# The label term of a graph block: from a TensorE product to one VectorE operation and a GpSimd addition, with a new order on every engine

### What is the reference?

```python
# x: (64, 128, 256), adj: (64, 128, 128) int32
h = jnp.maximum(_layernorm(x, axis=-1), 0.0)
mask = (adj > 0) | jnp.eye(N, dtype=bool)[None]
h = jax.nn.elu(gat_layer(h, mask, W1, att_src1, att_dst1, b1, concat=True))   # 4 heads of 128
h = gat_layer(h, mask, W2, att_src2, att_dst2, b2, concat=False)              # 1 head of 256
x = x + h
h = jnp.maximum(_layernorm(x, axis=-1), 0.0)
out = h + jnp.einsum('bni,doi->bno', h, weights)          # two directions, 256 x 256 each
out = out + jnp.take(bias, adj, axis=0).sum(axis=2)       # the label term
x = x + out
```

### What does the change do?

The two columns of counts, the label rows and their matmul go away. VectorE makes `labels_of` = n0 * `label_step` + `label_base` for each graph, GpSimd adds it to `x` once the second layer norm has read `x`, and `residual2` waits for that. ScalarE's copy into `lhs2` now waits for the second scores instead of for the convolution. The lists of all four compute engines are put in another order, with other lags for many steps.

```diff
--- before.py
+++ after.py
@@ -124,7 +124,8 @@
         ident_r = sb("ident_r", [128, 128], F32R)
         ident_bf = sb("ident_bf", [128, 128], BF16)
         off_diag = sb("off_diag", [128, 128], BF16)
-        label_rows = sb("label_rows", [128, D], F32R)
+        label_step = sb("label_step", [128, D])
+        label_base = sb("label_base", [128, D])
         row_marks = sb("row_marks", [128, H + 3])
         lost_marks = sb("lost_marks", [128, H])
         minus_half = sb("minus_half", [128, 2])
@@ -150,9 +151,7 @@
         att2_bc = stage(2, D)
         w1_att = stage(2, KD * HF)
         w2_att = stage(2, KH * D)
-        lab = stage(2, D)[0:1]
-        lab_f = stage(2, D)[0:1]
-        lab_parts = stage(4, D)[0:1].bitcast(F32R)
+        lab = stage(2, D)
         assert staged[0] >= (AHEAD + 1) * 2 * D
         w1_scores = sb("w1_scores", [128, 2, KD * H])
         w2_scores = sb("w2_scores", [128, 2, KH])
@@ -197,6 +196,7 @@
         P2 = two("P2", [128, 128])
         PT2 = two("PT2", [128, 128])
         h2n = two("h2n", [128, D])
+        labels_of = two("labels_of", [128, D])
         h2T_hi = two("h2T_hi", [128, KD, 128], F32R)
         h2T_lo = two("h2T_lo", [128, KD, 128], F32R)
         bn1 = sb("bn1", [128, TURN, 6])
@@ -220,10 +220,10 @@
         s_adj = [sem(f"adj_dma{j}") for j in range(2)]
         s_src1 = [sem(f"src1_dma{j}") for j in range(2)]
         s_src2 = [sem(f"src2_dma{j}") for j in range(2)]
-        s_w1dma, s_w2dma, s_w3dma, s_labdma, s_labrow = (sem(n) for n in ("w1dma", "w2dma", "w3dma", "labdma", "labrow"))
+        s_w1dma, s_w2dma, s_w3dma, s_labdma = (sem(n) for n in ("w1dma", "w2dma", "w3dma", "labdma"))
         s_ident, s_consts, s_prep, s_w3T, s_w3ready, s_w1ready, s_w2ready = (
             sem(n) for n in ("ident", "consts", "prep", "w3T", "w3ready", "w1ready", "w2ready"))
-        s_one, s_labparts = sem("one_row"), sem("label_parts")
+        s_one, s_lterm, s_xlab = sem("one_row"), sem("label_term"), sem("x_labelled")
         s_rowsdma, s_spread, s_b1 = sem("rowsdma"), sem("rows_spread"), sem("b1_known")
         s_b1dma, s_b1spread = sem("b1dma"), sem("b1_spread")
         s_w1hi, s_w1lo, s_w2hi, s_w2lo = (sem(n) for n in ("w1hi", "w1lo", "w2hi", "w2lo"))
@@ -236,7 +236,7 @@
             sem(n) for n in ("R1", "rows1_sb", "z1", "extra1", "max1", "exp1", "rsum1_done", "P1_done"))
         s_PT, s_PT1, s_attn1, s_E, s_elu_a, s_h1, s_h1hi, s_h1lo = (
             sem(n) for n in ("PT", "PT1_sb", "attn1", "elu_exp", "elu_a", "h1_done", "h1hi", "h1lo"))
-        s_xl2, s_ab2hi, s_n0col, s_ab2, s_xl2sb = sem("xl2"), sem("ab2hi"), sem("n0col"), sem("ab2_done"), sem("xl2_sb")
+        s_xl2, s_ab2hi, s_ab2, s_xl2sb = sem("xl2"), sem("ab2hi"), sem("ab2_done"), sem("xl2_sb")
         s_R2, s_rows2, s_z2, s_sc2, s_max2, s_exp2, s_rsum2, s_P2 = (
             sem(n) for n in ("R2", "rows2_sb", "z2", "extra2", "max2", "exp2", "rsum2_done", "P2_done"))
         s_P2T, s_PT2, s_attn2, s_x2, s_bn2, s_mv2, s_rs2a, s_rs2, s_h2n = (
@@ -369,6 +369,11 @@
                 pool.wait_ge(s_hn, g + 1)
                 pool.tensor_tensor(of_graph(x_all, g, D), of_graph(x_all, g, D), b2_bc[:, :], ALU.add).then_inc(s_xb, 1)
 
+            def add_labels(g, p):
+                pool.wait_ge(s_h2n, g + 1)
+                pool.wait_ge(s_lterm, g + 1)
+                pool.tensor_tensor(of_graph(x_all, g, D), of_graph(x_all, g, D), labels_of[p][:, :], ALU.add).then_inc(s_xlab, 1)
+
             def low_w1(g, p):
                 if not first(g):
                     return
@@ -382,7 +387,7 @@
                 pool.tensor_tensor(w2_lo[:, :, 0:D], w2_f[:, :, :], w2_hi[:, :, 0:D].bitcast(F32),
                                    ALU.subtract).then_inc(s_w2lo, 1)
 
-            pipeline(pool, [(inverse_std1, -3), (low_w1, -2), (mask_off_diagonal, -2), (add_bias2, 1), (low_w2, -1), (inverse_std2, 4), (normalise1, 0), (normalise2, 3), (split_h1, 1)])
+            pipeline(pool, [(add_bias2, 0), (inverse_std1, -4), (mask_off_diagonal, -3), (low_w2, -2), (inverse_std2, 3), (normalise2, 2), (normalise1, -1), (add_labels, 4), (split_h1, 0), (low_w1, -2)])
 
         @block.scalar
         def _(act):
@@ -396,16 +401,7 @@
             act.dma_start(b2_bc[:, :], b2.unsqueeze(0).broadcast_to([128, D])).then_inc(s_w2dma, 16)
             for j in range(2):
                 act.dma_start(w3_f[:, j, :, :], W3[j].rearrange("(k o) i -> o k i", o=128)).then_inc(s_w3dma, 16)
-            act.dma_start(lab[:, :, :], label_bias[0:2, :].unsqueeze(0)).then_inc(s_labdma, 16)
-
-            def place_label_rows(g, p):
-                if not first(g):
-                    return
-                act.wait_ge(s_consts, 1)
-                act.wait_ge(s_labparts, 1)
-                for j in range(2):
-                    act.dma_start(label_rows[LO * j:LO * j + 2, :].bitcast(F32),
-                                  lab_parts[:, 2 * j:2 * j + 2, :].bitcast(F32)).then_inc(s_labrow, 16)
+            act.dma_start(lab[:, :, :], label_bias[0:2, :].unsqueeze(0).broadcast_to([128, 2, D])).then_inc(s_labdma, 16)
 
             def no_edges(g, p):
                 if p % 2 == 0:
@@ -455,7 +451,7 @@
             def score_rows2(g, p):
                 act.wait_ge(s_R2, g + 1)
                 if after(g, 4):
-                    act.wait_ge(s_fin, g - 3)
+                    act.wait_ge(s_z2, g - 3)
                 act.activation(lhs2[p][0:ROWS, :], pC[p][0:ROWS, 0:128], ACT.Copy).then_inc(s_rows2, 1)
 
             def extra2(g, p):
@@ -512,7 +508,7 @@
                 act.wait_ge(s_w2dma, 64)
                 act.activation(w2_hi[:, :, 0:D], w2_f[:, :, :], ACT.Copy).then_inc(s_w2hi, 1)
 
-            pipeline(act, [(high_w1, -4), (copy_b1, -4), (exp1, 1), (relu_h, -1), (elu_exp, 2), (score_rows2, 3), (exp2, 4), (no_edges, -4), (score_rows1, -1), (high_w2, -2), (high_h1, 2), (extra1, 0), (copy_PT2, 4), (features2, 3), (copy_PT1, 1), (place_label_rows, 4), (relu_h2, 5), (extra2, 3)])
+            pipeline(act, [(features2, 4), (relu_h2, 6), (copy_PT1, 2), (extra2, 4), (exp1, 1), (relu_h, -1), (exp2, 4), (high_w1, -5), (high_w2, -2), (elu_exp, 2), (score_rows1, -1), (copy_b1, -3), (score_rows2, 3), (copy_PT2, 4), (high_h1, 2), (extra1, 0), (no_edges, -4)])
 
         @block.vector
         def _(dve):
@@ -527,8 +523,7 @@
                 dve.memset(ab2[p][:, :].bitcast(F32), 0.0)
             dve.memset(w1_att_cols[:, :, :, :].bitcast(F32), 0.0)
             dve.memset(one_row[:, :], 1.0).then_inc(s_one, 1)
-            dve.memset(minus_ones[:, :], -1.0)
-            dve.memset(label_rows[:, :].bitcast(F32), 0.0).then_inc(s_consts, 1)
+            dve.memset(minus_ones[:, :], -1.0).then_inc(s_consts, 1)
 
             dve.wait_ge(s_ident, 6)
             dve.tensor_copy(ident_r[:, :], ident[:, :])
@@ -621,11 +616,15 @@
                 if not first(g):
                     return
                 dve.wait_ge(s_labdma, 16)
-                dve.tensor_tensor(lab_f[:, 1, :], lab[:, 0, :], lab[:, 1, :], ALU.subtract)
-                link(dve.tensor_scalar(lab_f[:, 0, :], lab[:, 1, :], float(N), None, ALU.mult))
-                link(dve.tensor_copy(lab_parts[:, 0:2, :], lab_f[:, :, :]))
-                dve.tensor_tensor(lab_parts[:, 2:4, :], lab_f[:, :, :], lab_parts[:, 0:2, :].bitcast(F32),
-                                  ALU.subtract).then_inc(s_labparts, 1)
+                link(dve.tensor_tensor(label_step[:, :], lab[:, 0, :], lab[:, 1, :], ALU.subtract))
+                link(dve.tensor_scalar(label_base[:, :], lab[:, 1, :], float(N), None, ALU.mult))
+
+            def label_term(g, p):
+                dve.wait_ge(s_n0, g + 1)
+                if after(g, 2):
+                    dve.wait_ge(s_xlab, g - 1)
+                dve.scalar_tensor_tensor(labels_of[p][:, :], label_step[:, :], of_graph(n0_all, g, 1), label_base[:, :],
+                                         ALU.mult, ALU.add).then_inc(s_lterm, 1)
 
             def split_w3(g, p):
                 if not first(g):
@@ -756,13 +755,6 @@
                     dve.wait_ge(s_R2, g - 1)
                 dve.tensor_copy(ab2[p][:, 2:LO + 3:LO], pY[:, D:C2]).then_inc(s_ab2hi, 1)
 
-            def zero_counts(g, p):
-                dve.wait_ge(s_n0, g + 1)
-                if after(g, 2):
-                    dve.wait_ge(s_R2, g - 1)
-                dve.tensor_reduce(ab2[p][:, 1:LO + 2:LO], of_graph(n0_all, g, 1).broadcast_to([128, 2]).unsqueeze(2), AX.X,
-                                  ALU.max).then_inc(s_n0col, 1)
-
             def low_scores2(g, p):
                 dve.wait_ge(s_ab2hi, g + 1)
                 dve.tensor_tensor(ab2[p][:, 3:LO + 4:LO], pY[:, D:C2], ab2[p][:, 2:LO + 3:LO].bitcast(F32),
@@ -795,10 +787,10 @@
 
             def residual2(g, p):
                 dve.wait_ge(s_fin, g + 1)
-                dve.wait_ge(s_h2n, g + 1)
+                dve.wait_ge(s_xlab, g + 1)
```

(10 more changed lines are left out.)

### What does the profiler show before the change?

How to read it: one execution, slowest core, us unless ns; L and a number is a source line. 1 busy time by engine, 2 the same in 40 slices (tenths; PEclk the granted TensorE clock), 3 DMA queues, 4 the chain that set the end, 5 groups by cost and what they waited for, 6 DMA issues and landing times.

```text
span 498.2 us, 14971 instructions
## 1 busy us (share of the span) xinstructions
PE 471.5 (95%) x3428; PEld 423.6 (85%) x3428; DVE 433.4 (87%) x1885; ACT 399.8 (80%) x1476; POOL 324.8 (65%) x492
## 2 busy tenths in 40 slices
PE   4588999999999999999999999999999999999875
PEld 1366899999999999999999999999999999999853
DVE  6987898889989998999989998999989999898654
ACT  3258888888888888888888888888888888888831
POOL 3435776676766776677767766777666766776631
PEclk9999999999999999999999999999999999999996
DMA  7111111111011111111111111110111111000001
GB/s 210 45 33 34 36 56 33 56 55 57 23 54 54 54 40 46 54 54 42 34 53 54 54 33 53 54 54 30 46 54 54 54 33 53 22 24 25 21 23 42
DMA packets 29146, 23.70 MB, mean 48 GB/s; under 512 B 1976, under 2 KB 28860, under 8 KB 29120
## 3 DMA queue, kind: packets, MB, share of 16 engines
q1 hardware_dynamic: 27328, 21.44, 14.0%
q10 hardware_dynamic: 1792, 1.98, 1.5%
HBM read 14.56 MB, written 8.39 MB: 46 GB/s over the span
## 4 chain that ended last, share of the span: by engine, by line
PE 84%; issue 3%; DVE 1%; POOL 1%; ACT 1%; ACTq 0%; POOLq 0%; DVEq 0%
PE pA L913 11%; PE pY L925 6%; PE pX L886 6%; PE pY L926 6%; PE pY L927 6%; PE pX L887 6%; PE pX L888 6%; PE pC L950 5%; PE pA L906 5%; PE pF L969 3%; PE pF L970 3%; PE pF L971 3%; PE pH L958 3%; PE pZ L898 3%; PE pZ L895 3%
## 5 line engine op out<-in xcount | busy, mean ns | idle before, releaser
L437 ACT ACTIVATE L<-L,nmax 128x128 f32<-128x128 f32 x256 | 99.1, 391 | 5.0 <-DVE nmax L739 3.6
L331 POOL TENSOR_TENSOR h_lo<-h,h_hi 128x512 fp32r<-128x512 f32 x64 | 82.2, 1284 | 20.8 <-ACT h_hi L488 20.5
L347 POOL TENSOR_TENSOR P<-L,rsum 128x512 f32<-128x512 f32 x64 | 66.6, 1041 | 38.8 <-DVE rsum L745 38.7
L925 PE MATMUL pY<-w_hi,h_hi 128*128 128x258 f32 x256 | 76.2, 297 | 1.4 <-POOL h_lo L331 1.4
L926 PE MATMUL pY<-w_lo,h_hi 128*128 128x258 f32 x256 | 72.6, 284 | 0.0
L927 PE MATMUL pY<-w_hi,h_lo 128*128 128x258 f32 x256 | 72.2, 282 | 0.0
L453 ACT ACTIVATE elu_e<-pA,minus_ones 128x512 f32<-128x512 f32 x64 | 44.0, 688 | 32.0 <-PE pA L913 32.0
L913 PE MATMUL pA<-PT,xl 128*128 128x128 f32 x512 | 67.7, 275 | 0.0
L751 DVE SCALAR_TENSOR_TENSOR h<-elu_e,pA 128x512 f32<-128x512 f32 x64 | 44.0, 688 | 22.7 <-ACT elu_e L453 20.0
L913 PEld LDWEIGHTS pA<-PT,xl 128*128 128x128 f32 x512 | 62.2, 192 | 0.1
L739 DVE CUSTOM_DVE_ANT_0 L<-pZ,L 128x128 f32<-128x128 f32 x256 | 58.8, 286 | 3.1 <-ACT L L432 3.0
(11 more groups left out here) (154 smaller groups left out, 1601.4 us busy)
## 6 DMA issues: line engine op xcount, KB each, us to landing
x_all<-in_x SPq DMA_DIRECT2D x32, 256.0 KB, 2.8
out<-x_all SPq DMA_DIRECT2D x32, 256.0 KB, 2.2
adj_all<-in_adj SPq DMA_DIRECT2D x32, 128.0 KB, 2.5
x_all<-in_L_gnn_W ACTq DMA_DIRECT2D x2, 512.0 KB, 6.8
rhs<-lhs SPq DMA_DIRECT2D x64, 6.0 KB
rhs<-lhs SPq DMA_DIRECT2D x64, 1.0 KB
x_all<-in_L_gnn_weights ACTq DMA_DIRECT2D x2, 256.0 KB, 7.9
x_all<-in_L_gnn_att_src ACTq DMA_DIRECT2D x1, 128.0 KB, 7.0
```

Of the source, the lines that this page charges most:

```text
L331: pool.tensor_tensor(h1_lo[p][:, :, :].rearrange("p a b -> p (a b)"), h1[p][:, :], h1_hi[p][:, :, :].rearrange("p a b -> p (a b)").bitcast ...
L347: pool.tensor_tensor(P1[p][:, :, :], L1[p][:, :, :], rsum1[p][:, :].unsqueeze(2).broadcast_to([128, H, 128]), ALU.mult).then_inc(s_P1, 1)
L437: last = act.activation(L1[p][:, h, :], L1[p][:, h, :], ACT.Exp, bias=nmax1[p][:, h:h + 1], scale=-1.0, accum_out=sum1[p][:, h:h + 1])
L925: pe.matmul(pY[:, 0:C2], h1_hi[p][:, k, :], w2_hi[:, k, :], start=(k == 0), stop=False)
```

### How long did it take before?

| | before |
|---|---|
| median of 3 runs | 499.34 us (498.61 to 500.34) |
| span of the profiled execution | 498.2 us |
| TensorE matmuls, busy | 471.5 us (95%), 3428 instructions |
| TensorE weight loads, busy | 423.6 us (85%) |
| VectorE, busy | 433.4 us (87%), 1885 instructions |
| ScalarE, busy | 399.8 us (80%), 1476 instructions |
| GpSimd, busy | 324.8 us (65%), 492 instructions |
| the chain that ended last | TensorE 84% of the span |

### Faster or slower?

Slower: a run takes 11.7% more time than it did.

| | before | after |
|---|---|---|
| median | 499.68 us (4 runs) | 558.18 us (557.29 to 559.46, 4 runs) |
| ratio to before | | 1.117 (95% interval 1.1145 to 1.1196) |
| span of the profiled execution | 498.2 us | 557.3 us |
| mean distance of the same step from graph to graph, graphs 16 to 52 | 7.04 us | 8.00 us |

The kernel became 58.5 us slower. It is a loss of the steady state: the period grew by 0.96 us, and 0.96 x 60 = 58 us.

A forecast was written before the change was run, and what follows sets the result against it. TensorE was taken to bound the loop: 499.3 - 7.7 (label products) = 491.6 us, plus 1 us for VectorE's small slack gives 492.6 us, between 489.5 and 498.5.

The forecast's parts named there:

- TensorE bounds the loop, and a label product is worth 0.12 us: Loop, 140 to 440 us: TensorE busy every microsecond; removing the label product saves 64 x 0.12 = 7.7 us.
- VectorE's new operation costs 0.25 us more than what it replaces: VectorE swaps a 155 ns reduction for a 128x256 operation: about 0.25 us more a graph, off the critical path.
- VectorE is left with 6.65 us of work in a period of 6.91 us: VectorE's loop load: 0.91 x 7.03 + 0.25 = 6.65 us, slack 0.26 us a period; 1 us allowed for that.
- The new order is worth nothing either way, 1 us in the fill: The fill, where TensorE idles 14.5 us of the first 40, is put in another order: 1 us either way.
- GpSimd has room for 0.76 us more, so the addition is free: GpSimd's loop load with one more 128x256 addition of about 0.76 us: 5.7 us, which fits the period.
- The strongest way to the other side: VectorE keeps 0.63 us of waits and sets period 7.28 us: near 514 us, half of it 506; slower chance 0.13.

### Why was the prediction wrong?

The prediction was 492.6 us, 6.7 us faster, and the kernel took 558.2 us. The main cause of the outcome is that the new order starts two VectorE operations beside GpSimd operations that they wait for. The wait sits inside their durations: 0.50 us for layer_norm1 (0.90 instead of 0.40 us) and 0.26 us for the label term (0.73 instead of 0.47 us). VectorE, busy 91% of a period before, had no room for them and became the engine that sets the period, 8.00 instead of 7.04 us, some 60 times. Moving the label addition and the label term to other places of the same lists, with nothing else changed, took the kernel from 558.2 to 516.1 us; the same operations in the old lists took 495.3 us.

Point by point:

- **TensorE bounds the loop, and a label product is worth 0.12 us.** Right as a reading of the kernel before. With the new operations in the old order, where TensorE still sets the pace (busy 100 us of 100), the period fell from 7.04 to 6.95 us and the time to 495.3 us, 0.990 of before (0.9862 to 0.9934). That is 0.09 us of the 0.12 us a graph. In the changed kernel TensorE no longer sets the pace, and the saving became idle time: it was busy 93.6 us of every 100 us.
- **VectorE's new operation costs 0.25 us more than what it replaces.** Too low. The price was taken from an operation of the same width with one PSUM operand (0.41 us, spacing 0.33 us). The label term takes 0.47 us with GpSimd at rest and 0.73 us in its place in the changed kernel; its spacing (the distance to the next start) is 0.65 us there, against 0.07 us for the reduction that it replaces: 0.58 us more, not 0.25. With it left out (a small reduction in its stead) the period fell by 0.59 us and the kernel took 521.6 us.
- **VectorE is left with 6.65 us of work in a period of 6.91 us.** This is the step that failed. The work was 0.938 x 8.00 = 7.50 us. Of the 0.85 us between the two, 0.3 us are the label term. Some 0.5 us are layer_norm1, an operation that the diff does not touch, and which I therefore took as unchanged. Its mean of 0.53 us before, beside a neighbour of the same width and kind (layer_norm2) at 0.42 us, was a warning in the trace. In the kernel before it took about 0.41 us in every other period, and 0.62 to 0.68 us in the ones between, where GpSimd's mask operation ran beside it (the view of its source line, with minimum, median and maximum, and three rows of the timeline):

```profile
L690 DVE TENSOR_SCALAR hn<-x_all,mv,rstd x64: 381/526/733, 11.4 to 452.9; 128x256 f32 x44, 128x256 f32<-128x256 f32 x20
150.09 0.67 POOL L363 TENSOR_TENSOR mask_all<-mask_all,off_diag 128x256 bf16 x1
150.24 0.68 DVE L690 TENSOR_SCALAR hn<-x_all,mv,rstd 128x256 f32 x1
256.00 0.41 DVE L690 TENSOR_SCALAR hn<-x_all,mv,rstd 128x256 f32 x1
```

- **The new order is worth nothing either way, 1 us in the fill.** Right for the order alone: with the old operations in the new order the kernel took 498.3 us, 0.998 of before (0.9964 to 0.9994). Wrong for the order together with the new operations. An order decides which operations of the two engines stand side by side, and two changes that are each harmless made one that is not.
- **GpSimd has room for 0.76 us more, so the addition is free.** Its time was free, and the addition took 0.74 us against the 0.76 us of the forecast; what it holds up while it runs was not free. Moved to another place of GpSimd's list, it no longer stood beside layer_norm1: that fell from 0.91 to 0.40 us in the mean and the kernel from 558.2 to 539.4 us.
- **The strongest way to the other side: VectorE keeps its 0.63 us of waits and sets a period of 7.28 us, up to 514 us.** Right in that VectorE took over, wrong in the reason. Its visible idle time fell, from 0.63 to about 0.50 us a period; its busy time rose, by 1.1 us.

The mechanism in this trace: both stretched operations have all their 128x256 operands in SBUF, and both ended a fixed time after the GpSimd operation that they overlapped: layer_norm1 at 257.54 us, 0.14 us after the addition that had started 0.01 us after it, and the label term at 250.99 us, 0.29 us after the subtraction that had started 0.88 us ahead of it. To the nanosecond, and over the whole loop, these distances are 148 to 156 ns for layer_norm1 (graphs 8 to 61) and 279 to 287 ns for the label term (graphs 0 to 59). VectorE operations that read a tile from PSUM were not stretched: the 128x512 `h` took between 672 and 689 ns in all 64 executions, 62 of them with a GpSimd operation beside them. GpSimd pays in turn: its bias addition, started while the label term was still running, took 0.92 us and ended 0.60 us after it, and took 0.74 us in the kernel before (medians).

The Trainium skill states this as a rule, in "SBUF — State Buffer", section "Who interferes with whom": a VectorE instruction in a two-port mode, or one with two SBUF inputs beside a GpSimd instruction that reads SBUF, shares a pair of ports with GpSimd; whoever issues first has the pair, and the other waits until that one is done. The trace agrees that the label term is held (two SBUF input tiles, 0.73 against 0.47 us), and layer_norm1, which the page's list counts as `tensor_scalar` among the operations that can use both ports (0.90 against 0.40 us), and that the operations with a PSUM input are not. On who comes first it agrees for the label term, which starts behind the subtraction, and not for layer_norm1: by the starts in the profile, which are rough for GpSimd, the addition starts 3 to 46 ns after it, and layer_norm1 waits all the same.

What stays open: of the 62.9 us between the changed kernel and the same operations in the old order, the two stretched operations account for most. In starts, layer_norm1 takes 0.94 us of VectorE's period against 0.42 us and the label term 0.65 against 0.40 us, together 0.77 of the 1.04 us between the periods of 8.00 and 6.95 us. The remaining 0.27 us were not tested by a run. The traces show more idle time of VectorE, 0.51 against 0.35 us a period, and a third held operation: in every fourth period layer_norm2 took 0.62 instead of 0.42 us beside a GpSimd product, which it did not in the old order. Both are there as well with the old operations in the new order, at 7.01 us, where TensorE sets the pace and they cost nothing. That the loss is not from the PSUM tile `pH`, which the transposes of both layer norms share, is shown by the same run: its steps pass through `pH` in the same sequence in 7.01 us.

### What carries over to other kernels?

Work moved to GpSimd is not free because GpSimd has time: ask which VectorE operations with all operands in SBUF will run beside it, and price those at the remaining time of the GpSimd operation plus what they needed here after its end, 0.15 us for layer_norm1 and 0.28 us for the label term. An operation whose mean is well above its own minimum, with no idle time before it, can be waiting inside its duration, so compare minimum, median and maximum of a line before calling an engine's load fixed. Where a change adds operations and reorders lists, time each half alone: here the halves took 495.3 and 498.3 us and the whole 558.2 us.

### What did the runs show of the hardware?

- The time for which a VectorE instruction is held beside GpSimd is booked as its busy time: VectorE stood at 94%, and nearly nothing in the list of waits had it waiting for GpSimd. In the changed kernel the largest VectorE wait for GpSimd was 4.1 us in all.
- A VectorE instruction can lose to a GpSimd instruction that starts after it in the profile: layer_norm1 began at 256.65 us while a first GpSimd operation had 0.05 us to go, the next began at 256.66 us, and layer_norm1 waited for that one as well. It was so for graphs 8 to 61 (median of all 896 ns). The first operation is not needed for it. In every fourth period layer_norm2 began 0.07 us ahead of a GpSimd product with nothing of GpSimd running, and ended 0.15 us after it:

```profile
302.47 0.54 POOL L341 TENSOR_TENSOR rstd<-ve,minus_half 128x1 f32<-128x1 f32 x1
303.34 0.62 DVE L696 TENSOR_SCALAR h2n<-x_all,mv,rstd 128x256 f32 x1
303.40 0.40 POOL L354 TENSOR_TENSOR P<-L,rsum 128x128 f32<-128x128 f32 x1 [0.40 <-DVE rsum L771]
```

- The stretch depends on the places of the two operations to a tenth of a microsecond and feeds back: with layer_norm1 made 0.52 us shorter by moving the label addition, the label term behind it came earlier and became 0.24 us longer.
